# First products, last rows and running counts at the begin of an expert layer

## What was changed

- `shared_gu(0, 0)`'s gate half over `k = 0` is issued in the last step of the memory layer, between the last gradient product and `second`; its `k = 1` stands ahead of the turn of the last answers; its up half stays behind the logits. The order of the logits and of the last two tiles' transposes is changed to fit.
- VectorE adds the last answers and takes their moments ahead of normalising tile `LT - 1`. Tile `LT` is transposed into two PSUM banks, and VectorE copies one half to `hT`, ScalarE the other.
- The running counts over the 8 tiles, so far a product with a mask over 8 x 8 x 8 elements and a sum, become a copy to a buffer with zeros ahead of it and three additions shifted by 1, 2 and 4 tiles. GpSimd sets the zeros.
- The first block's transpose goes ahead of the shared expert's last two down products, and VectorE's copy of it ahead of four additions.

```diff
--- before.py
+++ after.py
@@ -2381,6 +2381,8 @@
                 grad_W2T(t - 1)
                 if t < NB:
                     grad_W2(t - 1)
+                else:
+                    tail.first_product(e, w, 0, 0)
             second(t)
             if t < NB:
                 if answered_tile(t) is not None:
@@ -2629,8 +2631,8 @@
     a_, aT = [ar(128, 768) for _ in range(2)], [ar(128, 6, 128) for _ in range(2)]
     sg = [ar(128, 256) for _ in range(3)]
     yS = [ar(128, 256) for _ in range(2)]
-    lg, pr, oh1, oh2, tmp, M, base, slot = [ar(128, NT, 8) for _ in range(8)]
-    cnt, nt, start, end = [ar(128, 8) for _ in range(4)]
+    lg, pr, oh1, oh2, tmp, M, slot = [ar(128, NT, 8) for _ in range(7)]
+    nt, start, end = [ar(128, 8) for _ in range(3)]
     pos, blk, row, g12 = [ar(128, 16) for _ in range(4)]
     g1, g2 = g12[:, 0:8], g12[:, 8:16]
     v1, v2, f_ = [ar(128, NT) for _ in range(3)]
@@ -2683,22 +2685,32 @@
                         x[:, 4 * half:4 * half + 4, :]).then_inc(sum_out.at(half, 16), 16)
         w.wait_ge(*added(NS - 1))
 
+    def first_product(e, w, j, k):
+
+        w.wait_ge(*c.hT_act((into, 3)))
+        w.wait_ge(*m.in_shared("mc"))
+        p = e.matmul(ps[:, sh_bank(0, 0) + j, :], sgu[:, k, 256 * j:256 * j + 128], hT[:, k, 0:512], start=(k == 0), stop=(k == 1))
+        if j and k:
+            p.then_inc(sh_up.at((0, 0)), 1)
+
     def pe(e, w):
         emptied = {}
 
         def logits(t):
-            w.wait_ge(*(c.hT_act((into, t)) if t < LT else c.hT_dve((into, t))))
+            w.wait_ge(*c.hT_act((into, t)))
+            if t == LT:
+                w.wait_ge(*c.hT_dve((into, t)))
             w.wait_ge(*m.in_shared("mc"))
             p = mm(e, ps[:, 7, 8 * t:8 * t + 8], [(hT[:, k, 128 * t:128 * t + 128], rw[:, k, :]) for k in range(2)])
             if t == LT:
                 p.then_inc(routed.at("logits"), 1)
 
-        def shared_gu(half, f, parts=(0, 1)):
+        def shared_gu(half, f):
             w.wait_ge(*(c.hT_dve((into, LT)) if half else c.hT_act((into, 3))))
             w.wait_ge(*m.in_shared("mc"))
             if half and f:
                 w.wait_ge(*sh_act((0, 1)))
-            for j in parts:
+            for j in range(2):
                 p = mm(e, ps[:, sh_bank(half, f) + j, :], [(sgu[:, k, 128 * (f + 2 * j):128 * (f + 2 * j) + 128], hT[:, k, 512 * half:512 * half + 512])
                                                            for k in range(2)])
                 if j:
@@ -2777,20 +2789,23 @@
             emptied[bank] = y_out(i)
 
         tail.turn_rows(e, w, LT - 2, 6, 256)
-        logits(0)
-        logits(1)
+        first_product(e, w, 0, 1)
         tail.turn_answers(e, w, LT, 2, 0)
+        for t in range(3):
+            logits(t)
         w.wait_ge(*c.hT_act((into, LT - 2)))
         tail.turn_rows(e, w, LT - 1, 6, 0)
-        for t in range(2, 5):
+        for t in range(3, 5):
+            logits(t)
+        w.wait_ge(*c.x_new((tt, LT)))
+        w.wait_ge(*c.normed((into, LT)))
+        for k in range(2):
+            c.turn(e, ps[:, 2 + k, 256:384], c.h[:, LT, 128 * k:128 * k + 128]).then_inc(c.hT_turned.at((into, LT, k)), 1)
+        for t in range(5, NT):
             logits(t)
         ended(w)
-        shared_gu(0, 0, (0,))
-        w.wait_ge(*c.x_new((tt, LT)))
-        tail.turn_rows(e, w, LT, 2, 256)
-        for t in range(5, NT):
-            logits(t)
-        shared_gu(0, 0, (1,))
+        for k in range(2):
+            first_product(e, w, 1, k)
         shared_gu(0, 1)
         w.wait_ge(*routing("chosen"))
         e.matmul(ps[:, 7, 0:64], tri, flat(M), start=True, stop=True)
@@ -2802,11 +2817,12 @@
         for k in range(2):
             table(k)
         shared_down(0, range(2, 4))
-        shared_down(1)
+        shared_down(1, range(2))
         for b, s in ((0, sh_act((1, 1))), (1, sh_act((1, 1))), (2, c.x_new((mo, "shared", 7))), (3, c.x_new((mo, "shared", 5))),
                      (4, c.x_new((mo, "shared", 1))), (5, c.x_new((mo, "shared", 3))), (6, c.hT_act((into, LT - 1))), (7, routing("gates"))):
             emptied[b] = s
         turn_block(0)
+        shared_down(1, range(2, 4))
         for i in range(NS):
             gate_up(i, 0)
             if i == 0:
@@ -2880,18 +2896,17 @@
                 w.wait_ge(*added(i - 2))
             e.tensor_scalar(yS[i % 2], ps[:, (5, 7)[i % 2], 0:256], gate[:, i:i + 1], None, ALU.mult).then_inc(y_out.at(i), 1)
 
-        norm_tile(c, e, w, into, LT - 1)
         tail.add_answers(e, w, LT, 2, 0)
         w.wait_ge(*c.x_new((tt, LT)))
         moments(c, e, w, into, LT)
+        norm_tile(c, e, w, into, LT - 1)
         w.wait_ge(*c.root(into))
         e.reciprocal(c.rs[:, LT:NT], c.sd[:, LT:NT]).then_inc(c.dv.at(), 1)
         w.wait_ge(*c.dv.now())
         e.tensor_scalar(c.h[:, LT, :], x[:, LT, :], c.mv[:, LT, 0:1], c.rs[:, LT:NT], ALU.subtract, ALU.mult).then_inc(c.normed.at((into, LT)), 1)
-        w.wait_ge(*c.hT_turned((into, LT)))
-        for k in range(2):
-            e.tensor_scalar(hT[:, k, 128 * LT:1024], ps[:, 2, 256 + 128 * k:384 + 128 * k], c.lng[:, k:k + 1], c.lnb[:, k:k + 1],
-                            ALU.mult, ALU.add).then_inc(c.hT_dve.at((into, LT) if k else None), 1)
+        w.wait_ge(*c.hT_turned((into, LT, 0)))
+        e.tensor_scalar(hT[:, 0, 128 * LT:1024], ps[:, 2, 256:384], c.lng[:, 0:1], c.lnb[:, 0:1],
+                        ALU.mult, ALU.add).then_inc(c.hT_dve.at((into, LT)), 1)
         ended(w)
         L = ps[:, 7, 0:64].rearrange("p (t e) -> p t e", e=8)
         w.wait_ge(*routed("logits"))
@@ -2913,8 +2928,9 @@
         e.tensor_tensor(v2, v2, v1, ALU.subtract).then_inc(routing.at("gap"), 1)
         R = ps[:, 7, 0:64].rearrange("p (t e) -> p t e", e=8)
         T = ps[:, 7, 64:128].rearrange("p (t e) -> p t e", e=8)
-        c4 = cmp_.rearrange("p (t e u) -> p t e u", e=8, u=8)
-        c3 = cmp_[:, 0:64].rearrange("p (a b) -> p a b", b=8)
+        Z = [cmp_[:, 128 * i:128 * i + 128].rearrange("p (t e) -> p t e", e=8) for i in range(2)]
+        base, cnt = Z[1][:, 7:15, :], Z[1][:, 15, :]
+        c3 = cmp_[:, 256:320].rearrange("p (a b) -> p a b", b=8)
         w.wait_ge(*prob("gate"))
         e.tensor_scalar(g1, g2, 1.0, None, ALU.add).then_inc(c.dv.at(), 1)
         w.wait_ge(*c.dv.now())
@@ -2922,13 +2938,13 @@
         w.wait_ge(*c.dv.now())
         e.tensor_tensor(g2, g2, g1, ALU.mult).then_inc(c.dv.at("gates"), 1)
         w.wait_ge(*routed("ranks"))
-        e.tensor_tensor(c4, ps[:, 7, 64:128].rearrange("p (u e) -> p e u", e=8).unsqueeze(1).broadcast_to([128, 8, 8, 8]),
-                        lt.unsqueeze(2).broadcast_to([128, 8, 8, 8]), ALU.mult).then_inc(c.dv.at(), 1)
+        w.wait_ge(*c.po("past the last"))
+        e.tensor_copy(Z[0][:, 8:16, :], T).then_inc(c.dv.at(), 1)
         w.wait_ge(*c.dv.now())
-        e.tensor_reduce(base, c4, AX.X, ALU.add).then_inc(c.dv.at(), 1)
-        w.wait_ge(*c.dv.now())
-        e.tensor_tensor(cnt, base[:, 7, :], T[:, 7, :], ALU.add).then_inc(c.dv.at(), 1)
-        w.wait_ge(*c.dv.now())
+        for i, back in enumerate((1, 2, 4)):
+            src, dst = Z[i % 2], Z[1 - i % 2]
+            e.tensor_tensor(dst[:, 8:16, :], src[:, 8:16, :], src[:, 8 - back:16 - back, :], ALU.add).then_inc(c.dv.at(), 1)
+            w.wait_ge(*c.dv.now())
         e.tensor_tensor(c3, cnt.unsqueeze(2).broadcast_to([128, 8, 8]), k128.unsqueeze(1).broadcast_to([128, 8, 8]),
                         ALU.is_gt).then_inc(c.dv.at(), 1)
         w.wait_ge(*c.dv.now())
@@ -2948,7 +2964,6 @@
             w.wait_ge(*c.dv.now())
             e.tensor_reduce(pos[:, i:i + 8], tmp, AX.X, ALU.add).then_inc(c.dv.at(), 1)
             w.wait_ge(*c.dv.now())
-        w.wait_ge(*c.po("past the last"))
         ce = cmp_[:, 0:16 * NS].rearrange("p (i s) -> p i s", s=NS)
         e.tensor_tensor(C_[:, :, 0:NS], pos.unsqueeze(2).broadcast_to([128, 16, NS]), iota.unsqueeze(1).broadcast_to([128, 16, NS]),
                         ALU.is_ge).then_inc(c.dv.at(), 1)
@@ -2989,8 +3004,8 @@
         e.scalar_tensor_tensor(ids, ps[:, 7, 0:NS], -1.0, empty, ALU.add, ALU.add).then_inc(routing.at("ids"), 1)
         e.tensor_copy(gate, ps[:, 7, NS:2 * NS]).then_inc(routing.at("gates"), 1)
         shared_down(0)
+        take_block(0)
         shared_down(1)
-        take_block(0)
         up_low(1, 0)
         gate_up(0, 0)
         take_block(1)
@@ -3051,10 +3066,13 @@
 
         e.activation(c.sd[:, 0:1], c.ident[:, 0:1], ACT.Sqrt).then_inc(c.ac.at(), 1)
         tail.take_rows(e, w, LT - 2, 6, 256)
-        tail.take_rows(e, w, LT - 1, 6, 0)
         w.wait_ge(*c.dv(("moments", into, LT)))
         w.wait_ge(*c.po("eps"))
         e.activation(c.sd[:, LT:NT], c.mv[:, LT, 1:2], ACT.Sqrt, bias=c.eps).then_inc(c.root.at(into), 1)
+        tail.take_rows(e, w, LT - 1, 6, 0)
+        w.wait_ge(*c.hT_turned((into, LT, 1)))
```

(5 more changed lines are left out.)

## The program it belongs to

```python
# memory layer: scan over 16 steps, 64 rows of 256 each
def step(params, x):
    z, y = x @ t_k.T, x @ t_v.T
    grads = jax.grad(loss_fn)(params, z, y)
    new_params = tree_map(lambda p, g: p - LR * g, params, grads)
    return new_params, _recon(new_params, x @ t_q.T)
...
# expert layer: 1024 rows of 256 here, 8 experts, the best 2 of each row
normed = (xt - mu) * rsqrt(var + LN_EPS) * ln_gamma + ln_beta
probs = softmax(normed @ router_w.T)
top_v, top_i = top_k(probs, 2)
gates = softmax(top_v)
out = sum over e of comb[:, e, None] * _swiglu(normed, gate_up_w[e], down_w[e])
out = out + _swiglu(normed, shared_gate_up_w, shared_down_w)
```

## Baseline

| | |
|---|---|
| time, median of 3 runs | 1830.26 us (1827.12 to 1839.62) |
| profiled execution: its own time | 1831.6 us |
| its span | 1829.8 us |
| TensorE busy in the span | 1775.2 us (97%) |
| VectorE busy | 1348.4 us (74%) |
| ScalarE busy | 1017.9 us (56%) |
| chain that ended last, share of TensorE | 78% |
| mean granted TensorE clock | 0.993 |

### Profiler output for the unedited kernel

How to read it: one execution, slowest core, us unless ns; L and a number is a source line. 1 busy time by engine, 2 the same in 40 slices (tenths; PEclk the granted TensorE clock), 3 DMA queues, 4 the chain that set the end, 5 groups by cost and what they waited for, 6 DMA issues and landing times.

```text
span 1829.8 us, 44764 instructions
## 1 busy us (share of the span) xinstructions
PE 1775.2 (97%) x17870; PEld 1548.1 (85%) x17870; DVE 1348.4 (74%) x2790; ACT 1017.9 (56%) x2138; POOL 939.3 (51%) x1178
## 2 busy tenths in 40 slices
PE   7999999999999999999999999999999999999998
PEld 6888888888878778899999999999999986668887
DVE  6888888888888877667766767676776755767775
ACT  5677676767667745455444445444444434526664
POOL 3787777777787527446433334333433313514553
PEclk9999999999999999999999999999999999989999
DMA  5121111211110110044222222222223007051111
GB/s 166 39 73 39 38 39 38 63 49 38 38 38 3 60 51 1 22 121 121 64 64 64 64 64 64 64 64 64 86 72 90 7 5 299 1 187 32 33 32 16
DMA packets 50750, 113.11 MB, mean 62 GB/s; under 512 B 4928, under 2 KB 37264, under 8 KB 49008
## 3 DMA queue, kind: packets, MB, share of 16 engines
q1 hardware_dynamic: 46128, 105.13, 19.2%
q0 software_dynamic: 4416, 5.12, 1.6%
HBM read 105.78 MB, written 5.37 MB: 61 GB/s over the span
## 4 chain that ended last, share of the span: by engine, by line
PE 78%; DVE 13%; ACT 4%; issue 3%; DMA 1%; POOL 1%; SPq 0%; DVEq 0%; POOLq 0%; ACTq 0%
PE ps L104 8%; PE ps L166 7%; PE ps L1782 6%; PE ps L514 5%; PE ps L495 5%; PE ps L472 4%; DVE arenaR L1903 3%; DVE arena L1909 3%; PE ps L2774 3%; PE ps L1783 3%; PE ps L489 3%; PE ps L424 2%; PE ps L1706 2%; PE ps L2748 2%; PE ps L2749 2%
## 5 line engine op out<-in xcount | busy, mean ns | idle before, releaser
L617 DVE TENSOR_REDUCE arena<-ps 128x1 f32<-128x400 f32 (+1 forms) x512 | 257.7, 565 | 84.1 <-PE ps L472 83.7
L777 ACT ACTIVATE arena<-ps 128x384 f32<-128x384 f32 (+1 forms) x512 | 223.3, 524 | 94.9 <-PE ps L495 93.8
L1782 PE MATMUL ps<-arenaR 128*128 128x386 f32 x768 | 266.3, 392 | 0.0
L878 POOL TENSOR_TENSOR arena<-arena 128x512 f32<-128x512 f32 (+1 forms) x152 | 197.4, 1299 | 77.4 <-ACT arena L777 69.1
L2013 ACT CAST arenaR<-ps 128x512 fp32r<-128x512 f32 (+1 forms) x256 | 123.0, 507 | 183.4 <-PE ps L166 174.5
L1783 PE MATMUL ps<-arenaR 128*128 128x194 f32 x768 | 194.8, 254 | 0.0
L166 PE MATMUL ps<-ident,wsb 128*128 128x128 f32 (+1 forms) x832 | 160.0, 273 | 2.2 <-ACT wsb L2038 1.7
L2038 ACT ACTIVATE wsb<-ps,arena 128x1200 f32<-128x1200 f32 x64 | 80.9, 1264 | 131.9 <-DVE arena L1962 131.9
L1783 PEld LDWEIGHTS ps<-arenaR 128*128 128x128 f32 x768 | 146.8, 191 | 0.0
L1782 PEld LDWEIGHTS ps<-arenaR 128*128 128x128 f32 x768 | 145.4, 189 | 0.7 <-DVE arenaR L1903 0.5
L1903 DVE TENSOR_TENSOR arenaR<-ps,arenaR 128x512 fp32r<-128x512 f32 (+1 forms) x256 | 138.2, 582 | 3.9 <-ACT arenaR L2013 3.5
(11 more groups left out here) (387 smaller groups left out, 5112.0 us busy)
## 6 DMA issues: line engine op xcount, KB each, us to landing
wsb<-in_ctx SPq DMA_DIRECT2D x16, 1152.0 KB
wsb<-in_ctxT SPq DMA_DIRECT2D x16, 800.5 KB, 4.9
wsb<-in_ctxT SPq DMA_DIRECT2D x32, 400.2 KB, 7.3
gu<-in_m_gu SPq DMA_DIRECT2D x8, 1536.0 KB, 19.1
arena<-in_ctxT SPq DMA_DIRECT2D x15, 800.5 KB, 5.1
arena<-in_ctxT SPq DMA_DIRECT2D x30, 400.2 KB, 7.4
dn<-in_m_dn SPq DMA_DIRECT2D x8, 768.0 KB, 10.0
wsb<-in_f_w SPq DMA_DIRECT2D x2, 1024.0 KB, 5.9
```

Of the source, the lines that this page charges most:

```text
L617: e.tensor_reduce(mx4[n % 2][:, u, i:i + 1], ps[:, at("look", n, i, u), 0:400 + (i == 3)], AX.X, ALU.max).then_inc(c.maxed.at((n, i, u)), 1)
L777: e.activation(v[:, u, 0:128 * GN[s]], ps[:, at("st", n, s, u), 0:128 * GN[s]], ACT.Exp).then_inc(c.exp_a.at((x0, n, s, u)), 1)
L878: e.tensor_tensor(sums_p[0:k], sums_p[0:k], v[0:k, :, 128 * t:128 * t + 128], ALU.add).then_inc(added_p.at((n, s)), 1)
L1782: e.matmul(o, PTh[:, t, :], v[:, t, 0:386], start=(t == 0), stop=False)
```

## On the chip

The kernel needs nearly the same time, 0.31% less.

The changed kernel takes 1824.86 us (median of 20 executions, 1822.04 to 1834.51) against 1830.64 us before (20 executions beside them, 1826.60 to 1840.11). The ratio is 0.9969, 95% interval 0.9959 to 0.998: 5.7 us less, between 3.7 and 7.5 us.

The account below looks back on a forecast made before the run. TensorE was taken to set the pace where the change acts. Filled begin waits 1.2, clock 2, counts 0.4 and third wait 1.2 sum to 4.8 us: 1830.26 - 4.8, about 1825.5 us, range 1820.5 to 1830.5.

Parts of the forecast that it names:

- Filled waits at the begin: TensorE's waits of 0.6 and 0.9 us, filled by the first product's gate halves and the logits: 1.2 us back.
- The running counts: VectorE's product and sum over 512 elements replaced: about 0.6 us less, only 0.4 us counting as TensorE is nearly full.
- The first block's transpose: Last shared down products cover TensorE's 1.3 us wait ahead of the first routed gate product: about 1.2 us back.
- The clock: Wide products run before narrow logits, so the low-clock stretch starts later and is shorter: about 2 us back; the drop stays.
- one trace's 5.1 us of loss: From 1609 to 1624 us TensorE is busy all 15 us at mean clock 0.66: about 5.1 us lost.
- The way to be slower that the forecast named: Longer narrow logits stretch, wide products behind at low clock: 5 us lost less 2.8 us, about 1832.5 us; slower by over 1% 0.01.

## Review

### Why the prediction was right, and where a step of it was off

The forecast was 4.8 us less, by four terms: waits of TensorE at the begin of the expert layer that are filled, a shorter stretch of TensorE at its low clock, a shorter VectorE chain for the running counts, and the first block's transpose moved into a wait. 5.7 us less was measured, with an interval of 3.7 to 7.5 us.

**The main cause.** The change fills waits of TensorE and shortens the VectorE chain that held it, which gains about 3 us at equal clock (3.2 us by the executions, 2.8 us by the traces); and TensorE's granted clock is higher on the mean, which gains about 1.3 us more (0.2 to 2.3 us). The sum is 4.1 to 4.5 us, inside the measured interval. The place of the shared expert's first product decides about both at the begin of the layer: with that product alone put back behind the logits the kernel took 1831.9 us, no less than the kernel before beside it (1829.17 us, ratio 1.001), while everything else of the change was there. At full clock that kernel was still 1.1 us (+-1.0) faster than the one before; the lower clock (0.9946 on the mean, 0.9960 before) took it back.

**Filled waits at the begin: forecast 1.2 us, measured about 1.4 us.** Two executions at full clock throughout show it, one of the changed kernel and one of the old order with two wide products added that are of no use to the result. In the changed kernel VectorE reads the logits 8.35 us after the start of the memory layer's last step (its product `first`), in the old order after 9.84 us, of which 0.06 us are due to the added products. TensorE's waits of 0.6 and 0.9 us there became none and 0.3 us. About 1.0 us of it comes from moving the first product, which by itself brought the logits to 8.79 us; the new order of the last rows, with their copy by two engines, brings the other 0.4 us.

**The running counts: forecast 0.4 us, measured 0.6 us there and 0.3 us net.** VectorE's chain became 0.6 us shorter, as counted from the two instructions of 0.69 us. I took only 0.4 us of it to count, since TensorE was busy for 9.09 of 9.5 us beside it; this step was off. With the old counts put back the stretch from the rank product (the product with the matrix of ones) to the table took 9.77 us instead of 9.18 us, so nearly all of it counted. The busy share hid part of TensorE's waiting: besides the 0.42 us ahead of the table's first product, the old chain held the first shared down products, which started 3.92 us after the rank product and start after 3.71 us now. In the changed kernel TensorE's own queue reaches back from the table to the rank product without a wait for VectorE, so a still shorter chain should gain next to nothing here. What I did not foresee is that GpSimd's last scatter of the kernel starts 0.3 us later with the new counts (2.3 us after the end of the one before it in all four traces that have them, 2.0 us in the four that have the old ones); its cause stays open.

**The first block's transpose: forecast 1.2 us, measured 1.0 us.** Put back behind all the down products it brought back the wait of 1.3 us, and the stretch from the table to the first routed gate product took 10.56 us instead of 9.53 us. The difference to the wait is mostly the new one of 0.3 us for the gather of the block's rows, which I had not counted.

**The clock: forecast 2 us, measured 1.3 us on the mean, with a wide margin; and the step under it missed.** I said that the drop to the low level should stay and be shorter. In one trace of the changed kernel it is: 6.8 us instead of 10.2 us. In another the low level does not come at all (the same 15 us, 1609 to 1624 us: mean clock 1.00 instead of 0.77). Whether the drop comes, and for how long, differs from one execution of the same kernel to the next. I read one trace's 5.1 us of loss as the kernel's own. What the kernel has is a mean: 0.9959 over 53 executions before, 0.9967 over 29 after, and 1.56 us for each 0.001. The direction holds, and wide products in the old waits do lift the clock: two that are of no use to the result lifted the mean from 0.9960 to 0.9979, and moving the first product alone lifted it from 0.9957 to 0.9968.

The Trainium skill bears on this in two places. Its page "TensorE: Matmul & The Clock Gate" (section "Terms") puts the price of a gated stretch at its length times the share of pulses that the gate holds back. Here the traces agree: the changed kernel's two traces differ by 6.8 us at half speed, by that rule 3.4 us, and the rank product starts 16.84 us behind `first` in one and 13.48 us in the other, 3.36 us apart. The same page (Part 1) says that the gate's count runs free of the program, so that one kernel can meet it differently from run to run. The two clocks of 0.77 and 1.00 for the same stretch of the same kernel fit that; that this is their cause is not shown.

**The profiled pair shows more than the forecast, and why.** At the second routed block the changed kernel's trace is 6.3 us ahead. About 3.1 us of it are the order of work and 3.2 us the clock: 1.5 us from the shorter low stretch at the begin (it costs 4.9 us before and 3.4 us after, against the traces at full clock), and 1.7 us because the trace of the kernel before has a second one around the first down products behind the table (clock 0.50 from 1637 to 1640 us): from the table to the first routed gate product it took 12.24 us, and 10.56 us in the same order of work at full clock. That trace of the changed kernel has no such stretch. I had not counted the second one, and it does not belong to the old order alone: the changed order with the old counts put back has a mean clock of 0.85 in that stretch in its trace.

**The way to be slower that the forecast named is in part real.** It was that one longer run of narrow logits, with all wide products behind it, would keep the clock low for longer. The change has two wide products ahead of the logits; with those put back behind them the mean clock was 0.9946, the lowest measured, and the time 1831.9 us. A longer low stretch was not seen in that kernel's one trace, though (6.8 us, as in the changed kernel). That the time is near the 1832.5 us of the forecast is luck: the sum behind it took 5 us for the clock and all other gains as kept.

**How much of the sum is luck.** The four measured terms are 1.4, 0.6, 1.0 and 1.3 us, and 0.3 us are lost at the end: about 4.0 us against the 4.8 us forecast. Each term lies within 0.7 us of its forecast, and their errors have both signs; the interval of the measured 5.7 us takes in both sums.

**What stays open.** Whether the change has a higher mean clock than the old kernel rests on a difference of 0.0008 with a margin of 0.0007. The gain at full clock by the executions differs between calls, since the kernel before alone differed by 1.5 us (+-0.7) at full clock between two of them; the 2.8 us of the traces are from one pair of executions.

### What to carry to other kernels

Look for waits of the busy engine that precede a stretch of narrow matmuls, and put wide products that are ready anyway into them: it fills the wait and can keep the clock up. Where TensorE's granted clock changes level, one trace is a draw: take the mean clock of many executions, and compare orders of work on traces that have the same clock in the stretch. A busy share does not bound what a shorter chain on another engine gives: here TensorE's idle time beside the chain was 0.4 us, and 0.6 us came back. And look at the end of the kernel as well as at the place of the change: 0.3 us of the gain was lost there.

### What the runs showed of the hardware that was not expected

- TensorE can stay at the low level while it is busy all the time: in the kernel before from 1610 to 1619 us it was busy every microsecond by the profile, at a clock of 0.50, with wide products of 512 columns on both sides of 12 narrow instructions of 8 columns.
- Two wide products, some 2 us of work in waits of the old order, raised the mean clock of a whole kernel of 1830 us by 0.0019 (0.9979 against 0.9960), 3.0 us by the slope of 1.56 us for 0.001. By the executions they cost 0.9 us (+-0.9) at full clock; in the trace they set TensorE back by 0.06 us.
- At full clock the end of the choice of experts is set by VectorE's chain from the logits (in one trace of the changed kernel the choice is made at 1618.40 us, and the first rank product starts at 1618.66 us); with the low level at the begin TensorE's own queue of wide products sets it (1617.86 and 1620.65 us in another).
